# A two-layer graph attention kernel on one Trainium2 core: exponentials kept in PSUM, masked on the way to SBUF

## The chip, the cores and the metric

The kernel runs on one core of one Trainium2 chip. The metric is the device time of one execution in microseconds (us); lower is better. Engines are named as in the profile: PE (TensorE; PEld its weight loads), DVE (VectorE), ACT (ScalarE), POOL (GpSimd) and SP (SyncE, which here only issues DMAs).

## What is computed

`x` is 2048 x 256, `adj` a 2048 x 2048 matrix of zeros and ones with a full diagonal, `W_stack` holds two 256 x 512 weights. All is fp32.

```python
def _gat_layer(x, W, adj):
    proj = x @ W
    Wh, Ws = jnp.split(proj, 2, axis=-1)
    scores = Wh @ Ws.T
    a = jax.nn.softmax(scores, axis=-1) * adj
    out = a @ Wh
    out = out + x
    return jax.nn.leaky_relu(out, NEG_SLOPE)

for l in range(2):
    h = _gat_layer(h, W_stack[l], adj)      # h starts as x
out = _layernorm(x + h, axis=-1)
```

The softmax runs over whole rows of scores; the mask is multiplied in afterwards, so the row sums are those of the unmasked exponentials.

## The kernel before

Each fp32 matmul is made of three: operands are split into a rounded high part and a low rest (`_hi`, `_lo`). Rows are worked off in 16 tiles of 128 per layer, 32 in all; `g = l * T + s` numbers them through. The scores of one tile are 128 x 2048 fp32, which fill the four banks of the PSUM tensor `scores` (512 columns each, index `c`). There is only one such tensor, so the next tile's scores go into the same banks. Two further PSUM tensors of two banks each, `pv` and `tp`, take the value products and transposes.

One tile goes through these steps:

- PE, `score(l, s, b)` (L864): 24 matmuls write the four banks (L880 to L882, six for each bank).
- DVE, `maximum` and `negate_max` (L570, L575): the row maximum of each bank, then of all four.
- ACT, `exponentials` (L428): four Exp activations (L434), one for each bank, from `scores` (PSUM) into `probs` (SBUF), with the row sums into `bank_sum`.
- DVE, `mask` (L578): four `tensor_tensor` multiplications (L589) of `probs` with `adj_sb`, in place. Both inputs are in SBUF.
- SP and ACT, `move_quadrants` (L202) and `move_last_quadrants` (L438): 16 DMAs of 32 x 512 rearrange `probs` into `moved` (three of four on SP's queue, L209; one of four on ACT's, L447).
- Two tiles later DVE transposes `moved` in 32 x 32 blocks to `probsT` (L606), ACT rounds it to `probsT_hi` (L414), POOL makes `probsT_lo` (L276), and PE multiplies both with the values in `weigh` (L912, L922).
- One tile later still, the result is scaled (ACT L403), `x` is added (POOL L281, DVE L620), and the leaky ReLU follows (DVE L632). In the second layer only, POOL adds the first `x` (L286), DVE takes statistics (L638, L646), POOL makes the inverse deviation (L291 to L307), and ACT writes the normalised rows (L420).

Every engine has its own instruction stream, written out by hand; nothing is scheduled. A stream is in order, and semaphores connect the streams. PE's stream for the bulk of a layer is `score(s)`, `weigh(s-2)`, `score(s+1)`, `weigh(s-1)`, and so on. At a layer's start it is `score(0)`, projections, `score(1)`, projections, `score(2)`, a projection, `weigh(0)`, `score(3)`. DVE's `step` (L670) is: transposes of tile s-2, four maxima of tile s with the additions of tile s-3 between them, in layer two the statistics of tile s-3, then the mask of tile s. In layer two the first mask of a tile waits for those statistics (`await_statistics`, L640). ACT's `step` (L451) is: rounding of the next queries `yT_hi` (L395), `pv_lo`, in layer two the normalisation, the four roundings of tile s-2, the four exponentials of tile s, then its four DMAs, which wait for the mask. POOL's `step` (L310) is: `yT_lo` (L271), `pv_lo` plus `x` (L281), two `probsT_lo`, in layer two `resid` (L286), two more `probsT_lo`, then in layer two the four small operations.

Three waits hang on what the change touches. `exponentials` waits with each bank for `quads_moved` of the tile before (L433), since it overwrites `probs`, which the DMAs read. `score` waits with each bank for `probs_ready` (L873), the Exp that has read this bank for the last time; `queries` does so once for a whole layer (L850). `mask` waits for `probs_ready` of its own bank (L586).

Of the kernel before, what the change touches and what calls it, by code (L numbers as in the profile page):

```python
# [7 lines left out]
ALU = mybir.AluOpType  # L8
ACT = mybir.ActivationFunctionType
# [3 lines left out]
BANK = 512  # L13
BLK = 32
# [4 lines left out]
def gat_resnorm_kernel(nc: bass.Bass, x: bass.AP, adj: bass.AP, W: bass.AP, out: bass.AP):  # L19
# [27 lines left out]
    with ExitStack() as ctx:  # L47
# [3 lines left out]
        def sem(name):  # L51
            return ctx.enter_context(nc.semaphore(name))
# [67 lines left out]
        scores_ready = sem("scores_ready")  # L120
        bank_max_ready = sem("bank_max_ready")
        neg_max_ready = sem("neg_max_ready")
        probs_ready = sem("probs_ready")
        row_sum_ready = sem("row_sum_ready")
        inv_sum_ready = sem("inv_sum_ready")
        masked = sem("masked")
# [57 lines left out]
        def moves_done(g):  # L184

            return 16 * A * g + 16 * A
# [171 lines left out]
        def _(act):  # L358
# [69 lines left out]
            def exponentials(l, s, b):  # L428
                g = l * T + s
                act.wait_ge(neg_max_ready, g + 1)  # L430
                for c in range(C):
                    if not (isinstance(s, int) and g == 0):
                        act.wait_ge(quads_moved[c], moves_done(g - 1))  # L433
                    nc.scalar.activation(probs[:, c * BANK:(c + 1) * BANK], scores[:, c, :], ACT.Exp,  # L434
                                         bias=neg_max[:, b:b + 1], accum_out=bank_sum[:, b, c:c + 1]
                                         ).then_inc(probs_ready, 1)

            def move_last_quadrants(l, s, b):  # L438
                g, a = l * T + s, A - 1
# [96 lines left out]
        def _(dve):  # L536
# [41 lines left out]
            def mask(l, s, b, finishing=False):  # L578
                g = l * T + s
                dve.wait_ge(adj_loaded[b], 8 * (g - b) + 16)  # L580
                for c in range(C):
                    chunk = probs[:, c * BANK:(c + 1) * BANK].rearrange("p (m r) -> p m r", r=2 * BLK)
                    allowed = adj_sb[:, b, :].rearrange("p (m c r) -> p c m r", c=C, r=2 * BLK)[:, c, :, :]
                    if natural(l, s):
                        allowed = adj_sb[:, b, c * BANK:(c + 1) * BANK].rearrange("p (m r) -> p m r", r=2 * BLK)
                    dve.wait_ge(probs_ready, C * g + c + 1)  # L586
                    if c == 0 and l == L - 1 and finishing:
                        await_statistics(s)
                    nc.vector.tensor_tensor(chunk, chunk, allowed, ALU.mult).then_inc(masked, 1)  # L589
                    if c == 0 and l == L - 1 and finishing:  # L590
                        aggregate(1 - b)

# [192 lines left out]
        def _(pe):  # L785
# [58 lines left out]
            def queries(l, n):  # L844
# [2 lines left out]
                if l == 0 and n == 1:  # L847
                    pe.wait_ge(wT_split, 2 * L)
                if l > 0 and n < 2:
                    pe.wait_ge(probs_ready, C * l * T)  # L850
                if n >= 2:
                    pe.wait_ge(y0_stored, l * C + n - 1)
                    pe.wait_ge(y1_stored, l * C + n - 1)
# [10 lines left out]
            def score(l, s, b):  # L864
# [5 lines left out]
                    pe.wait_ge(y1_stored, (l + 1) * C)  # L870
                for c in range(C):
                    if not (isinstance(s, int) and s == 0):
                        pe.wait_ge(probs_ready, C * (g - 1) + c + 1)  # L873
                    for k in range(K):
                        if natural(l, s):
                            hi, lo = (a[:, k, c * BANK:(c + 1) * BANK] for a in (keys_hi, keys_lo))
                        else:
                            hi, lo = keys_of_bank(keys_hi, k, c), keys_of_bank(keys_lo, k, c)
                        dst = scores[:, c, :]
                        nc.tensor.matmul(dst, yT_hi[:, b, k, :], hi, start=(k == 0), stop=False)  # L880
                        nc.tensor.matmul(dst, yT_hi[:, b, k, :], lo, start=False, stop=False)  # L881
                        mm = nc.tensor.matmul(dst, yT_lo[:, b, k, :], hi, start=False, stop=(k == K - 1))  # L882
                    mm.then_inc(scores_ready, 1)
# [136 lines left out]
```

## Time and profile before

| | us |
|---|---|
| median of three runs | 438.73 (438.71 to 438.87) |
| the profiled execution | 437.71 |
| its span, first to last instruction | 435.8 |
| PE busy | 423.8 (97%) |
| DVE busy | 346.6 (80%) |
| POOL busy | 258.9 (59%) |
| ACT busy | 213.7 (49%) |

The granted TensorE clock was 0.999 of full speed over the span. The profiled execution lies 1.9 us above its own span and 1.02 us below the median of the three timed runs; durations below are from it. Four views of the profile are used. The timeline lists instructions by start time with their duration. The view of one source line gives the shortest, median and longest duration of its instructions. The chain of work that ended last is followed back from the end, each step to what released it. The table of waits names who waited for whom. A busy PE share of 97% says little by itself, since the ends of matmuls are modelled: the distance between the starts of like matmuls in neighbouring tiles is the better measure of how fast PE goes through its stream.

### The profile page before, as it was taken

To read this page: it belongs to the slowest core of one execution; us is meant where nothing else is said; L and a number is where in the kernel's file an instruction comes from. 1 tells how busy PE (TensorE), PEld (TensorE's weight loads), DVE (VectorE), ACT (ScalarE), POOL (GpSimd) and SP (SyncE) were. 2 spreads that over 40 slices of the span, in tenths; PEclk is the share of its full clock that TensorE was granted. 3 is DMA by queue.
4 is the path that set the end of the run, shared out by engine and by line. 5 is a ranking of instruction groups with operands and counts; after the bars stand their busy time and mean duration, and the time that the engine had idled before them with its cause. 6 is when DMAs were issued, how large, how long until landed. Compare 5 with 4: busy or idle time off the path is not lost.

```text
span 435.8 us, 8059 instructions
## 1 busy us (share of the span) xinstructions
PE 423.8 (97%) x2234; PEld 358.7 (82%) x2234; DVE 346.6 (80%) x626; ACT 213.7 (49%) x507; POOL 258.9 (59%) x273
## 2 busy tenths in 40 slices
PE   8999999999999999999999999999999999999994
PEld 7888888888888888888888878787888888888774
DVE  3635799989898888898544678999999999999965
ACT  4523465555454545545423355545555555555550
POOL 2110166656565656664641025888889989888882
PEclk9999999999999999999999999999999999999999
DMA  8402767676666666766400276657666666676401
GB/s 287 195 0 60 208 188 205 182 199 186 199 186 199 184 200 184 202 182 193 134 0 2 66 211 185 196 178 211 198 203 192 203 193 202 194 202 190 121 12 38
DMA packets 33399, 71.62 MB, mean 164 GB/s; under 512 B 8800, under 2 KB 12896, under 8 KB 29280
## 3 DMA queue, kind: packets, MB, share of 16 engines
q1 hardware_dynamic: 27424, 63.20, 48.4%
q10 hardware_dynamic: 5952, 8.13, 7.4%
q8 instruction: 11, 0.18, 0.2%
q14 instruction: 12, 0.10, 0.1%
HBM read 36.70 MB, written 2.10 MB: 89 GB/s over the span
## 4 chain that ended last, share of the span: by engine, by line
PE 52%; DVE 17%; POOL 12%; issue 8%; ACTq 4%; ACT 3%; DMA 1%; DVEq 1%; POOLq 1%; SPq 0%
PE pv L912 13%; DVE probs L589 10%; POOL probsT_lo L276 7%; PE scores L881 7%; PE scores L882 7%; PE scores L880 7%; PE pv L922 7%; ACTq L447 3%; POOL resid L286 2%; PE scores L858 2%; POOL pv_lo L281 2%; DVE bank_max L570 2%; PE scores L860 2%; PE scores L859 2%; DVE probsT L606 1%
## 5 line engine op out<-in xcount | busy, mean ns | idle before, releaser
L276 POOL TENSOR_TENSOR probsT_lo<-probsT,probsT_hi 128x512 fp32r<-128x512 f32 x124 | 168.4, 1385 | 3.9 <-ACT probsT_hi L414 3.9
L912 PE MATMUL pv<-wh,probsT_hi 128*128 128x512 f32 x496 | 135.0, 394 | 0.4 <-ACT probsT_hi L414 0.3
L589 DVE TENSOR_TENSOR probs<-probs,adj_sb 128x512 f32<-128x512 f32 x128 | 109.9, 905 | 19.4 <-ACT probs L434 17.2
L434 ACT ACTIVATE probs<-scores,neg_max 128x512 f32<-128x512 f32 x128 | 86.4, 688 | 75.6 <-DVE neg_max L575 75.2
L271 POOL TENSOR_TENSOR yT_lo<-yT,yT_hi 128x256 fp32r<-128x256 f32 x32 | 23.7, 741 | 131.9 <-ACT yT_hi L395 131.9
L880 PE MATMUL scores<-keys_hi,yT_hi 128*128 128x512 f32 x256 | 100.3, 392 | 1.0 <-ACT probs L434 1.0
L881 PE MATMUL scores<-keys_lo,yT_hi 128*128 128x512 f32 x256 | 100.0, 391 | 0.0
L882 PE MATMUL scores<-keys_hi,yT_lo 128*128 128x512 f32 x256 | 99.9, 390 | 0.0
L912 PEld LDWEIGHTS pv<-wh,probsT_hi 128*128 128x128 f32 x496 | 86.6, 189 | 13.7 <-issue 0.8
L922 PEld LDWEIGHTS pv<-wh,probsT_lo 128*128 128x128 f32 x512 | 76.3, 188 | 18.8 <-POOL probsT_lo L276 9.6
L570 DVE TENSOR_REDUCE bank_max<-scores 128x1 f32<-128x512 f32 x128 | 84.9, 683 | 7.6 <-PE scores L882 7.2
L922 PE MATMUL pv<-wh,probsT_lo 128*128 128x256 f32 x512 | 83.7, 285 | 1.8 <-POOL probsT_lo L276 0.8
L606 DVE STREAM_TRANSPOSE probsT<-moved 128x512 f32<-128x512 f32 x124 | 76.9, 674 | 0.0
L414 ACT CAST probsT_hi<-probsT 128x512 fp32r<-128x512 f32 x124 | 68.1, 618 | 6.3 <-DVE probsT L606 6.3
L880 PEld LDWEIGHTS scores<-keys_hi,yT_hi 128*128 128x128 f32 x256 | 48.1, 188 | 10.5 <-issue 1.2
L882 PEld LDWEIGHTS scores<-keys_hi,yT_lo 128*128 128x128 f32 x256 | 48.1, 188 | 10.3
L881 PEld LDWEIGHTS scores<-keys_lo,yT_hi 128*128 128x128 f32 x256 | 48.0, 188 | 9.1
L395 ACT CAST yT_hi<-yT 128x256 fp32r (+1 forms) x32 | 13.1, 409 | 72.2 <-PE scores L882 45.7
L281 POOL TENSOR_TENSOR pv_lo<-pv_lo,x_all 128x256 f32<-128x256 f32 x31 | 23.0, 741 | 18.5 <-ACT pv_lo L403 18.5
L434 ACT ACTIVATION_READ_ACCUMULATOR probs<-scores,neg_max 128x1 f32 x128 | 25.9, 203 | 0.0
L550 DVE TENSOR_TENSOR keys_lo<-tp,keys_hi 128x512 fp32r<-128x512 f32 x16 | 10.5, 686 | 16.9 <-ACT keys_hi L370 16.9
L557 DVE TENSOR_TENSOR wh<-pv,wh 128x512 fp32r<-128x512 f32 x16 | 10.9, 689 | 13.5 <-ACT wh L375 13.5
(85 smaller groups left out, 376.8 us busy)
## 6 DMA issues: line engine op xcount, KB each, us to landing
adj_sb<-in_adj_dram SPq DMA_DIRECT2D x32, 1024.0 KB, 5.2
moved<-probs SPq DMA_DIRECT2D x372, 64.0 KB, 2.0
moved<-probs ACTq DMA_DIRECT2D x124, 64.0 KB, 2.3
out_dram<-normed SPq DMA_DIRECT2D x16, 128.0 KB, 4.9
moved<-in_L_gnn_W_stack_dram SPq DMA_DIRECT2D x2, 512.0 KB, 6.3
x_all<-in_x_dram SPq DMA_DIRECT2D x2, 512.0 KB, 5.9
x_all<-in_x_dram SPq DMA_DIRECT2D x1, 768.0 KB, 8.1
x_all<-in_x_dram SPq DMA_DIRECT2D x1, 256.0 KB, 2.9
```

The source lines that it names most:

```text
L276: nc.gpsimd.tensor_tensor(probsT_lo[:, j, :], probsT[:, j, :], probsT_hi[:, j, :].bitcast(F32), ALU.subtract).then_inc(probsT_split, 1)
L281: nc.gpsimd.tensor_tensor(pv_lo[:, b, :], pv_lo[:, b, :], x_all[:, l, t, :], ALU.add).then_inc(pv_rest_ready, 1)
L414: nc.scalar.copy(probsT_hi[:, j, :], probsT[:, j, :]).then_inc(probsT_hi_ready, 1)
L434: nc.scalar.activation(probs[:, c * BANK:(c + 1) * BANK], scores[:, c, :], ACT.Exp, bias=neg_max[:, b:b + 1], accum_out=bank_sum[:, b, c:c ...
L570: nc.vector.tensor_reduce(bank_max[:, b, c:c + 1], scores[:, c, :], AX_X, ALU.max).then_inc(bank_max_ready, 1)
L589: nc.vector.tensor_tensor(chunk, chunk, allowed, ALU.mult).then_inc(masked, 1)
L606: nc.vector.transpose(probsT[:, j, :].rearrange("p (i a q) -> p a i q", i=JB, a=A), moved[:, b, :, (j // 2) * D:(j // 2 + 1) * D].rearrang ...
L880: nc.tensor.matmul(dst, yT_hi[:, b, k, :], hi, start=(k == 0), stop=False)
L881: nc.tensor.matmul(dst, yT_hi[:, b, k, :], lo, start=False, stop=False)
L882: mm = nc.tensor.matmul(dst, yT_lo[:, b, k, :], hi, start=False, stop=(k == K - 1))
L912: nc.tensor.matmul(pv[:, b, :], hi, wh[:, m, :], start=first and i == 0, stop=False)
L922: mm = nc.tensor.matmul(pv[:, b, 0:D], lo, wh[:, m, 0:D], start=False, stop=final and i == JB - 1)
```

## The change

`exponentials` now writes each bank's exponentials back over the scores, in the same PSUM bank. `mask` reads them there, multiplies by `adj_sb` and writes the result to `probs` in SBUF. The semaphore `probs_ready` becomes `exps_ready`. The waits follow the buffers: `probs` is now first written by `mask`, so the wait for `quads_moved` moves from ACT to DVE; a PSUM bank is now last read by `mask`, so PE's `score` and `queries` wait for `masked` instead of the Exp. The number and the order of the arithmetic instructions stay the same on every engine.

```diff
@@ exponentials (ACT)
                 for c in range(C):
-                    if not (isinstance(s, int) and g == 0):
-                        act.wait_ge(quads_moved[c], moves_done(g - 1))
-                    nc.scalar.activation(probs[:, c * BANK:(c + 1) * BANK], scores[:, c, :], ACT.Exp,
+                    nc.scalar.activation(scores[:, c, :], scores[:, c, :], ACT.Exp,
                                          bias=neg_max[:, b:b + 1], accum_out=bank_sum[:, b, c:c + 1]
-                                         ).then_inc(probs_ready, 1)
+                                         ).then_inc(exps_ready, 1)
@@ mask (DVE)
                 for c in range(C):
-                    chunk = probs[:, c * BANK:(c + 1) * BANK].rearrange("p (m r) -> p m r", r=2 * BLK)
+                    kept = probs[:, c * BANK:(c + 1) * BANK].rearrange("p (m r) -> p m r", r=2 * BLK)
+                    exps = scores[:, c, :].rearrange("p (m r) -> p m r", r=2 * BLK)
...
-                    dve.wait_ge(probs_ready, C * g + c + 1)
+                    dve.wait_ge(exps_ready, C * g + c + 1)
+                    if not (isinstance(s, int) and g == 0):
+                        dve.wait_ge(quads_moved[c], moves_done(g - 1))
                     if c == 0 and l == L - 1 and finishing:
                         await_statistics(s)
-                    nc.vector.tensor_tensor(chunk, chunk, allowed, ALU.mult).then_inc(masked, 1)
+                    nc.vector.tensor_tensor(kept, exps, allowed, ALU.mult).then_inc(masked, 1)
@@ queries (PE)
                 if l > 0 and n < 2:
-                    pe.wait_ge(probs_ready, C * l * T)
+                    pe.wait_ge(masked, C * l * T)
@@ score (PE)
                     if not (isinstance(s, int) and s == 0):
-                        pe.wait_ge(probs_ready, C * (g - 1) + c + 1)
+                        pe.wait_ge(masked, C * (g - 1) + c + 1)
```

PE's stream at the third tile of layer one (`score(0, 2)`), behind the last product of `make_m(1)`. Before:

```order
L803 MATMUL tp<-probsT_hi,probsT_lo 128x256
L880 MATMUL scores<-keys_hi,yT_hi 128x512 [waits probs_ready,yT_split]
L881 MATMUL scores<-keys_lo,yT_hi 128x512
L882 MATMUL scores<-keys_hi,yT_lo 128x512
L880 MATMUL scores<-keys_hi,yT_hi 128x512
```

The same place with the change (the file is one line longer from here on):

```order
L804 MATMUL tp<-probsT_hi,probsT_lo 128x256
L881 MATMUL scores<-keys_hi,yT_hi 128x512 [waits masked,yT_split]
L882 MATMUL scores<-keys_lo,yT_hi 128x512
L883 MATMUL scores<-keys_hi,yT_lo 128x512
L881 MATMUL scores<-keys_hi,yT_hi 128x512
```

No instruction moved; the first matmul of the tile (and of each further bank) waits for DVE's mask instead of ACT's Exp.

DVE's stream at the second tile of layer one, from the value rounding to the mask. Before:

```order
L557 TENSOR_TENSOR wh<-pv,wh 128x2x256 [waits wh_hi_ready] x2
L570 TENSOR_REDUCE bank_max<-scores 128x1 [waits scores_ready] x4
L575 TENSOR_REDUCE neg_max<-bank_max 128x1 [waits bank_max_ready]
L589 TENSOR_TENSOR probs<-probs,adj_sb 128x512 [waits probs_ready,adj_loaded1]
L589 TENSOR_TENSOR probs<-probs,adj_sb 128x512 [waits probs_ready] x3
```

With the change:

```order
L555 TENSOR_TENSOR wh<-pv,wh 128x2x256 [waits wh_hi_ready] x2
L568 TENSOR_REDUCE bank_max<-scores 128x1 [waits scores_ready] x4
L573 TENSOR_REDUCE neg_max<-bank_max 128x1 [waits bank_max_ready]
L590 TENSOR_TENSOR probs<-scores,adj_sb 128x512 [waits quads_moved0,exps_ready,adj_loaded1]
L590 TENSOR_TENSOR probs<-scores,adj_sb 128x512 [waits quads_moved1,exps_ready]
L590 TENSOR_TENSOR probs<-scores,adj_sb 128x512 [waits quads_moved2,exps_ready]
L590 TENSOR_TENSOR probs<-scores,adj_sb 128x512 [waits quads_moved3,exps_ready]
```

The four masks take one input from PSUM, and each has the wait for its bank's DMAs, which stood on ACT's four Exp before.

## Rows read from the trace of the kernel before

**Rows 1.** The page's first part: busy us of each engine, share of the span, instructions.

```profile
PE 423.8 (97%) x2234; PEld 358.7 (82%) x2234; DVE 346.6 (80%) x626; ACT 213.7 (49%) x507; POOL 258.9 (59%) x273
```

**Rows 2.** Timeline of PE, start and duration: L912 begins a weighing, L880 a tile's scores.

```profile
109.93 1.07 PE L912 MATMUL pv<-wh,probsT_hi 128*128 128x512 f32 x4
...
115.52 0.40 PE L880 MATMUL scores<-keys_hi,yT_hi 128*128 128x512 f32 x1
...
126.59 0.40 PE L880 MATMUL scores<-keys_hi,yT_hi 128*128 128x512 f32 x1
...
266.04 0.40 PE L880 MATMUL scores<-keys_hi,yT_hi 128*128 128x512 f32 x1
...
278.34 0.40 PE L880 MATMUL scores<-keys_hi,yT_hi 128*128 128x512 f32 x1
...
346.53 0.49 PE L880 MATMUL scores<-keys_hi,yT_hi 128*128 128x512 f32 x1
...
402.67 0.40 PE L880 MATMUL scores<-keys_hi,yT_hi 128*128 128x512 f32 x1
```

**Rows 3.** Chain of work that ended last, one turn in layer two: start, us, what.

```profile
342.21 0.75 POOL resid L286
...
342.98 0.44 DVE stats L638
...
343.61 1.14 DVE probs L589
...
346.37 0.69 DVE probs L589
```

**Rows 4.** Single source lines: shortest/median/longest duration in ns, first and last start.

```profile
L589 DVE TENSOR_TENSOR probs<-probs,adj_sb x128: 655/682/1809, 38.2 to 414.7; 128x512 f32<-128x512 f32 x128
```

```profile
L632 DVE SCALAR_TENSOR_TENSOR resid<-pv_sum x15: 425/501/1457, 272.4 to 427.1; 128x256 f32<-128x256 f32 x15
```

```profile
L620 DVE SCALAR_TENSOR_TENSOR pv_sum<-pv,inv_sum,pv_lo x31: 465/476/486, 64.8 to 426.6; 128x256 f32<-128x256 f32 x31
```

```profile
L557 DVE TENSOR_TENSOR wh<-pv,wh x16: 681/692/693, 12.5 to 263.6; 128x512 fp32r<-128x512 f32 x16
```

```profile
L276 POOL TENSOR_TENSOR probsT_lo<-probsT,probsT_hi x124: 1272/1299/1798, 54.0 to 421.2; 128x512 fp32r<-128x512 f32 x124
```

**Rows 5.** Timeline at the start of `score(0, 2)`, all engines.

```profile
47.22 0.69 DVE L589 TENSOR_TENSOR probs<-probs,adj_sb 128x512 f32<-128x512 f32 x1 [0.92 <-ACT probs L434]
...
47.28 0.19 PEld L880 LDWEIGHTS scores<-keys_hi,yT_hi 128*128 128x128 f32 x1
```

**Rows 6.** Timeline at the start of `score(1, 2)`, all engines.

```profile
253.45 1.29 DVE L589 TENSOR_TENSOR probs<-probs,adj_sb 128x512 f32<-128x512 f32 x2 [0.92 <-ACT probs L434]
253.46 0.19 PEld L880 LDWEIGHTS scores<-keys_hi,yT_hi 128*128 128x128 f32 x1 [1.18 <-issue]
```

**Rows 7.** Timeline of PE over the third-last and second-last weighing.

```profile
408.15 1.07 PE L912 MATMUL pv<-wh,probsT_hi 128*128 128x512 f32 x4
...
414.29 2.40 PE L891 MATMUL scores<-ident,probs 128*128 128x128 f32 x16
...
423.32 0.28 PE L914 MATMUL pv<-wh,probsT_hi 128*128 128x256 f32 x1
```

**Rows 8.** Single source lines of ACT: shortest/median/longest duration in ns.

```profile
L434 ACT ACTIVATE probs<-scores,neg_max x128: 676/689/716, 37.3 to 412.3; 128x512 f32<-128x512 f32 x128
```

```profile
L395 ACT CAST yT_hi<-yT x32: 406/408/420, 28.6 to 393.6; 128x256 fp32r x20, 128x256 fp32r<-128x256 f32 x12
```

```profile
L414 ACT CAST probsT_hi<-probsT x124: 605/619/630, 53.3 to 417.8; 128x512 fp32r<-128x512 f32 x124
```

**Rows 9.** Timeline of POOL and of PE around the first weighing that waits in layer two.

```profile
274.72 2.99 POOL L276 TENSOR_TENSOR probsT_lo<-probsT,probsT_hi 128x512 fp32r<-128x512 f32 x2
```

```profile
276.06 0.74 PE L922 MATMUL pv<-wh,probsT_lo 128*128 128x256 f32 x4 [0.27 <-POOL probsT_lo L276]
```

**Rows 10.** Table of waits, whole run: who waited for whom, us, times, longest.

```profile
ACT probs L434 <- DMA moved<-probs: 0.5, 1, 0.5
```

More of the change, by code:

```diff
@@ L122, in gat_resnorm_kernel @@
         neg_max_ready = sem("neg_max_ready")
-        probs_ready = sem("probs_ready")
+        exps_ready = sem("exps_ready")
         row_sum_ready = sem("row_sum_ready")
```

## The prediction

> **What bounds the kernel now.** I read the page's busy shares first: PE 97%, DVE 80%, POOL 59%, ACT 49% [rows 1]. That points to PE, but shares are averages over two layers with different work, so I went to PE's timeline. In layer one the scores of neighbouring tiles start 126.59 - 115.52 = 11.07 us apart, of which the weighing takes 115.52 - 109.93 = 5.59 us; PE's matmuls follow without a hole [rows 2]. So 11.07 us is what PE's stream costs when nothing holds it. In layer two, from the fifth tile (278.34) to the last (402.67) there are eleven steps in 124.33 us, 11.30 each [rows 2]. Something adds 0.23 us to each.
>
> The chain of work that ended last shows it. It is on PE through layer one. In layer two it runs through other engines in a ring: POOL's `resid`, statistics on DVE, the first mask for 1.14 us, and on to the last mask at 346.37 [rows 3]; behind that follow ACT's last DMA and `yT_hi`, then POOL's `yT_lo`, `pv_lo`, two `probsT_lo` and the next `resid`. From the start of the first mask to the end of the last is 343.61 to 347.06, 3.45 us on this ring, and the ring, 11.30, is a little longer than PE's 11.07.
>
> **The masks become shorter where POOL is busy.** The view by source line gives the mask 682 ns in the median and up to 1809 ns [rows 4]. The stretch hits DVE operations with two SBUF inputs: L632, which reads `pv_sum` twice, goes from 501 up to 1457 ns. Operations of the same kind with one input in PSUM never stretch: L620 stays within 465 to 486 ns over 31 instances, L557 within 681 to 693 over 16 [rows 4], and both run beside POOL's work too. POOL's own L276 goes from 1299 up to 1798 ns [rows 4]. I read this as one of the two waiting for the other. With its exponentials in PSUM the mask joins the group of L557, so I take 690 ns for each, always; the bounds for its fixed cost are 681 and 693. The gap between masks is then set by ACT, whose Exp takes 689 ns [rows 8]. Four masks need about 4 x 0.65 = 2.6 us and the small aggregation 0.1, 2.7 instead of 3.45; POOL's pair of `probsT_lo` beside them takes about 2.55 (twice 1.30, started slightly before the other's end) instead of 2.99 [rows 4, 9]. Those 0.75 us on the ring are three times the 0.23 that it lacks. What is late next is PE itself at 11.07.
>
> Sum for the steady part of layer two: 124.33 - 11 x 11.07 = 2.56 us gained.
>
> Just before that part, from 266.04 to 278.34 PE needs 12.30 us for a step [rows 2], 1.23 too many, because POOL's `probsT_lo` come late; the wait of 0.27 us at 276.06 is one piece [rows 9]. POOL's second pair would end at 274.72 + 2.55 = 277.27 instead of 277.71, so the next scores could begin 0.44 us earlier, at 277.9. This gain holds even though PE comes to this step later (below): the shift there eats slack, not time. Gain 0.45 us.
>
> The end: the third-last weighing runs 408.15 to 414.29, 6.14 us against 5.59, so 0.55 lost. From 414.29 to 423.32 are 9.03 us for transposes of 2.40 and a weighing of 5.59, so 1.04 lost, of which I count 0.95 [rows 7]. With the ring ahead of PE by then, I expect both losses to go. The last weighing waits for roundings on ACT and DVE that hang on a chain through POOL; I leave it as it is (bounds: between 0.5 less and 0.3 more). Gain 1.5 us.
>
> **The new wait of PE costs something at the start of each layer.** A bank of scores is free only after its mask. In steady state that is hidden: a mask's first bank in layer two ends at 344.75 [rows 3], while PE's next scores begin at 346.53 [rows 2]; in layer one there is still more room. What hides it is the weighing between two tiles' scores. At a layer's start no weighing stands there. In `score(0, 2)` PE's weights load at 47.28, just as the mask starts at 47.22 for 0.69 us [rows 5]. With the new wait they load at 47.91 plus about 0.1 of signalling, 48.0: 0.73 us late. At `score(0, 1)` a longer stretch of projections stands ahead and the same reckoning gives next to nothing. The further banks come 1.4 us apart and their masks 0.65, so they wait for nothing. Behind PE in layer one all is driven by PE, without a hole to absorb it: cost 0.75 us, plus or minus 0.2.
> In layer two the load at 253.46 coincides with the mask at 253.45 [rows 6], so PE is again 0.78 us later. There it costs nothing: PE waits for POOL afterwards, with the 1.23 us above as cover. If that cover were gone it would cost 0.78.
>
> **Exp into PSUM.** No row has ACT writing to PSUM. Nearest are its copies: 128x512 from SBUF takes 619 ns, 128x256 takes 408 [rows 8], and the Exp from PSUM 689. Without a reason for a different rate I take 689 unchanged. Bounds: 0.05 less, or, if reading and writing PSUM shared one path and each element counted twice, 2 x (619 - 408) = 422 ns more.
>
> The Trainium skill (Perfetto Trace Analysis, section Optimizing Scalar/DVE Operations) gives DVE an access overhead of about 60 ns on SBUF and 125 on PSUM, and ScalarE about 93 on SBUF and 51 on PSUM. By that rule each mask would cost 65 ns more and each Exp 42 less, and the sum would lose some 0.1 to 0.2 us more than mine at the layers' starts; the trace speaks against the first half for this shape, since the unstretched mask (682) and L557 (692) are 10 ns apart [rows 4].
>
> **The moved wait.** DVE now waits for the DMAs of the tile before. ACT's Exp waited for them once in the run, for 0.5 us [rows 10], and the mask comes 0.92 us after its Exp has started [rows 5]. What covers it is the tile's length of 11 us, against twelve DMAs on SP's queue behind a first mask. Queued behind this wait on DVE are the transposes and the next maxima. I take zero; if SP's queue grew by a microsecond or two, that would be the price.
>
> **Sum.** -2.56 - 0.45 - 1.5 + 0.75 = -3.76 us, say 3.75. On the profiled execution: 437.71 - 3.75 = 434.0. That execution lies 1.02 us under the median, so the timed median should be 438.73 - 3.75 = 435.0 us, 0.85% less.
>
> **Rivals.**
> 1. The ring shortens but does not free PE: POOL's eleven operations for a tile are in a fixed order between `yT_hi` and the shift, and the step stays at, say, 11.2 while the end keeps most of its losses. Gain 11 x 0.1 + 0.5, cost 0.75: 438.73 - 0.85 = 437.9. For it: more than half of the ring is POOL's, and only 0.44 us of that shrinks. Against: the ring lacks just 0.23.
> 2. The mask is stretched by POOL even with one input from PSUM. Then only the new wait is left: 438.73 + 0.75 = 439.5. Against it stand 47 instances of L620 and L557; for it only that none of them is this very access with strided `adj_sb`.
> 3. Slower: the Exp into its own PSUM bank costs 422 ns more, the upper bound above. Layer one pays 1.6 us at its two starts. In layer two three tiles' exponentials lie on the chain before 278, 4 x 0.42 = 1.7 each, 5 in all, of which some 0.45 is regained; the steady part still reaches 11.07 (gain 2.55), and the end gains about 1. In sum 1.6 + 4.6 - 2.55 - 1 = +2.6: 441.3. It decides from about 0.25 us more for each Exp: my gain of 3.75 is lost at some 6 us for each 0.42. For it: in-place access in one bank is shown nowhere. Against: nothing in the ACT rows depends on where it reads.
> 4. The new wait holds PE in every tile, as a slower case of layer two: it would need masks 1.8 us later than now, which only rival 3 could bring.
>
> **How the numbers follow.** Forecast 0.70, own range 433.9 to 436.4 (bounds of the end, of the start of layer two and of the 0.75). Rival 1 0.13, rival 2 0.06, rival 3 0.09, others 0.02. The range takes the forecast and rival 1: 433.7 to 438.0. A measurement can tell about 0.2% here, 0.88 us, so rival 1 lies at the border of "same": I give faster 0.79, same 0.10, slower 0.11.
>
> **What would show it.** In the profile after: the mask's longest duration near 700 ns and L276's near 1310; L880 starts 11.07 apart in layer two from the fifth tile on; no PE wait for `probsT_lo` there; a hole of about 0.7 us before `score(0, 2)` put down to the mask; PE's layer one otherwise unchanged and later by 0.75; the Exp at 0.65 to 0.69. The forecast is wrong if the Exp reads 0.9 or more, if the mask still has a tail above 1 us, or if a new hole stands before scores in the steady part.

## The result and the profile after

The changed kernel takes 433.04 us (median of 4 runs, 432.91 to 433.19), the kernel before in the same comparison 438.80 us (4 runs, 438.71 to 438.91). The ratio is 0.9867, with an interval of 0.9852 to 0.9881. That is 5.8 us faster, where 3.7 were forecast, and it lies below the lower end of the range, 433.7.

Of the page, the engines' busy times (part 1) and one of the costliest groups (part 5):

```profile
PE 419.5 (97%) x2234; PEld 360.3 (84%) x2234; DVE 330.6 (77%) x626; ACT 213.9 (50%) x507; POOL 236.8 (55%) x273
...
L881 PE MATMUL scores<-keys_hi,yT_hi 128*128 128x512 f32 x256 | 100.0, 391 | 2.1 <-DVE probs L590 2.1
```

Against [rows 1], DVE's busy time fell by 16.0 us and POOL's by 22.1; neither engine does less arithmetic. PE's share is the same 97%, so the share tells nothing of what was won. The new wait of PE stands in the group shown: 2.1 us in the whole run, where the same group waited 1.0 us for the Exp before.

The same source lines as [rows 4] and [rows 8], in the trace after:

```profile
L590 DVE TENSOR_TENSOR probs<-scores,adj_sb x128: 655/691/693, 38.4 to 410.0; 128x512 f32<-128x512 f32 x128
...
L633 DVE SCALAR_TENSOR_TENSOR resid<-pv_sum x15: 425/860/1447, 273.2 to 422.4; 128x256 f32<-128x256 f32 x15
...
L276 POOL TENSOR_TENSOR probsT_lo<-probsT,probsT_hi x124: 1272/1296/1503, 54.5 to 416.5; 128x512 fp32r<-128x512 f32 x124
...
L432 ACT ACTIVATE scores<-scores,neg_max x128: 650/662/688, 37.5 to 409.2; 128x512 f32<-128x512 f32 x128
```

The mask's longest duration went from 1809 ns to 693: the tail is gone. L276's longest fell from 1798 to 1503. L633, which still reads `pv_sum` twice from SBUF, kept its tail, and its median even rose from 501 to 860. The Exp is 27 ns shorter in the median.

That the masks waited for POOL can be read from where the long ones lie. In the trace of before, 38 of the 128 masks took over 720 ns, and each of them ran for at least 0.28 us beside an instruction of POOL on 128x256 or 128x512 elements. In the trace after, 36 masks run beside such instructions, and none of them takes over 693 ns. POOL waited too: its small operations on 128x1 elements in layer two run beside the masks, and they became shorter. First before, then after:

```profile
L291 POOL TENSOR_TENSOR var_eps<-mean_var,eps x16: 190/646/647, 278.3 to 432.2; 128x1 f32<-128x1 f32 x16
```

```profile
L291 POOL TENSOR_TENSOR var_eps<-mean_var,eps x16: 191/192/283, 278.1 to 427.5; 128x1 f32<-128x1 f32 x16
```

The same holds for L301 (633 to 192 ns in the median) and L296 (846 to 551).

PE's timeline at four places that [rows 2] and [rows 5] showed of before (start, duration, what, idle time before it): the start of `score(0, 2)`, and the first scores of the fourth, fifth and last tile of layer two.

```profile
48.25 0.19 PEld L881 LDWEIGHTS scores<-keys_hi,yT_hi 128*128 128x128 f32 x1 [0.60 <-issue]
48.28 0.47 PE L881 MATMUL scores<-keys_hi,yT_hi 128*128 128x512 f32 x1 [0.43 <-DVE probs L590]
...
267.50 0.40 PE L881 MATMUL scores<-keys_hi,yT_hi 128*128 128x512 f32 x1
...
278.79 0.40 PE L881 MATMUL scores<-keys_hi,yT_hi 128*128 128x512 f32 x1
...
400.57 0.40 PE L881 MATMUL scores<-keys_hi,yT_hi 128*128 128x512 f32 x1
```

The hole in front of `score(0, 2)` is there, released by the mask. From the fifth tile to the last are 400.57 - 278.79 = 121.78 us for eleven steps, 11.07 each, against 124.33 before. From the fourth to the fifth are 11.29 instead of 12.30.

The chain of work that ended last, cut to 340 to 350 us in layer two, is now PE alone:

```profile
by line: PE pv L913 37.0%; PE pv L923 18.9%; PE scores L883 16.1%; PE scores L882 16.0%; PE scores L881 16.0%
```

The table of waits for 270 to 395 us has, of PE's waits for POOL, one that is left. The second fence is the same window of the first trace of the kernel before: waits in us, their number, the longest.

```profile
PEld pv L923 <- POOL probsT_lo L276: 0.4, 1, 0.4
```

```profile
PEld pv L922 <- POOL probsT_lo L276: 6.1, 15, 0.7
```

The end, PE's timeline after, against [rows 7]: PE's own transposes of the last tile's `probs`, the start of the second-last weighing, and the start of the last one.

```profile
411.65 2.09 PE L892 MATMUL scores<-ident,probs 128*128 128x128 f32 x16
...
413.49 1.17 PE L913 MATMUL pv<-wh,probsT_hi 128*128 128x512 f32 x4
...
419.17 0.28 PE L915 MATMUL pv<-wh,probsT_hi 128*128 128x256 f32 x1
```

PE's first scores of each tile and the starts of the weighings cut both executions into stretches that add up to the span:

| stretch | before, us | after, us | difference | forecast |
|---|---|---|---|---|
| start to first scores of layer one | 30.72 | 30.95 | +0.23 | 0 |
| layer one, first to fifth tile | 40.51 | 40.96 | +0.45 | +0.75 |
| fifth tile to start of layer two | 165.85 | 165.85 | 0.00 | 0 |
| layer two, first to fifth tile | 41.26 | 41.03 | -0.23 | -0.45 |
| fifth to last tile, 11 steps | 124.33 | 121.78 | -2.55 | -2.56 |
| last tile's scores to the end | 33.13 | 30.53 | -2.60 | -1.50 |
| span | 435.8 | 431.1 | -4.70 | -3.75 |

The masks of the last tile, the second to the fourth of them, from DVE's timeline. First before, then after:

```profile
412.52 2.89 DVE L589 TENSOR_TENSOR probs<-probs,adj_sb 128x512 f32<-128x512 f32 x3
```

```profile
408.74 1.95 DVE L590 TENSOR_TENSOR probs<-scores,adj_sb 128x512 f32<-128x512 f32 x3
```

The executions themselves took 437.71 and 432.91 us, 4.80 apart. The medians are 5.76 apart. So two things had to be explained: 1.1 us more at the end, and about 1 us that the two traces do not have.

### The profile page after: what moved, and what is told of

Its sections match the earlier page's. It is cut to its first block, busy times and chain, and to the rows that moved or that the text cites. A ratio compares the mean times of both kernels' runs of the same rounds, so it can differ in the third digit from the quotient of the medians.

```text
span 431.1 us, 8132 instructions
## 1 busy us (share of the span) xinstructions
PE 419.5 (97%) x2234; PEld 360.3 (84%) x2234; DVE 330.6 (77%) x626; ACT 213.9 (50%) x507; POOL 236.8 (55%) x273
## 4 chain that ended last, share of the span: by engine, by line
PE 86%; DVE 6%; POOL 3%; ACT 2%; issue 1%; ACTq 0%; POOLq 0%; DVEq 0%
PE pv L913 25%; PE pv L923 13%; PE scores L881 13%; PE scores L882 13%; PE scores L883 13%; PE scores L859 2%; PE scores L861 2%; PE scores L860 2%; DVE bank_max L568 2%; ACT scores L432 2%; POOL probsT_lo L276 2%; DVE probs L590 1%; PE tp L821 1%; PE pv L841 1%; PE pv L840 1%
## 5 line engine op out<-in xcount | busy, mean ns | idle before, releaser
L276 POOL TENSOR_TENSOR probsT_lo<-probsT,probsT_hi 128x512 fp32r<-128x512 f32 x124 | 161.2, 1327 | 5.8 <-ACT probsT_hi L414 5.8
L432 ACT ACTIVATE scores<-scores,neg_max 128x512 f32<-128x512 f32 x128 | 84.4, 660 | 95.3 <-DVE neg_max L573 95.3
L568 DVE TENSOR_REDUCE bank_max<-scores 128x1 f32<-128x512 f32 x128 | 86.7, 687 | 19.7 <-PE scores L883 19.5
L590 DVE TENSOR_TENSOR probs<-scores,adj_sb 128x512 f32<-128x512 f32 x128 | 82.6, 685 | 24.3 <-ACT scores L432 23.6
L923 PEld LDWEIGHTS pv<-wh,probsT_lo 128*128 128x128 f32 x512 | 77.9, 189 | 11.6 <-POOL probsT_lo L276 1.4
L923 PE MATMUL pv<-wh,probsT_lo 128*128 128x256 f32 x512 | 81.7, 281 | 0.3 <-POOL probsT_lo L276 0.3
L432 ACT ACTIVATION_READ_ACCUMULATOR scores<-scores,neg_max 128x1 f32 x128 | 26.0, 203 | 0.0
```

Of the source, the lines that this page charges most:

```text
L276: nc.gpsimd.tensor_tensor(probsT_lo[:, j, :], probsT[:, j, :], probsT_hi[:, j, :].bitcast(F32), ALU.subtract).then_inc(probsT_split, 1)
L432: nc.scalar.activation(scores[:, c, :], scores[:, c, :], ACT.Exp, bias=neg_max[:, b:b + 1], accum_out=bank_sum[:, b, c:c + 1]).then_inc(ex ...
L568: nc.vector.tensor_reduce(bank_max[:, b, c:c + 1], scores[:, c, :], AX_X, ALU.max).then_inc(bank_max_ready, 1)
L590: nc.vector.tensor_tensor(kept, exps, allowed, ALU.mult).then_inc(masked, 1)
L923: mm = nc.tensor.matmul(pv[:, b, 0:D], lo, wh[:, m, 0:D], start=False, stop=final and i == JB - 1)
```

## The experiments

Theory A is the prediction's: the stretched masks are two-input operations that wait on POOL, and everything won comes from the mask's source. Rival B: part of it comes from the Exp's new destination or from the waits that moved. For the size of the end, A says that the masks of the end itself count; rival C says that the end is only reached with less delay (the two expectations on the last two tiles call it theory B). Unless another edit is named, each kernel is the changed one with what the diff shows.

**First set, on one chip; the kernel before took 438.37 us there (17 runs).**

The mask reads SBUF again, nothing else goes back. `probs` is set to 1.0 once at the start. The exponentials then never reach `probs`, so the output is not the reference's.

```diff
@@ mask (DVE)
-                    exps = scores[:, c, :].rearrange("p (m r) -> p m r", r=2 * BLK)
+                    exps = probs[:, c * BANK:(c + 1) * BANK].rearrange("p (m r) -> p m r", r=2 * BLK)
@@ start of POOL's program
+            nc.gpsimd.memset(probs[:], 1.0).then_inc(probs_set, 1)
```

> The changed kernel with one thing undone: the mask takes its first input from probs in SBUF again (in place), while Exp still writes over the scores in PSUM and all waits stay as changed. The masked values are then not the exponentials, so the output is not the reference's. Theory (the two-input SBUF read is what waits for POOL): the mask has its tail above 1 us again, layer two goes back to about 11.3 us a tile, and the time is that of the kernel before plus the new wait, 439.0 to 439.7 us. Rival (the gain comes from the moved waits or the faster Exp): the time stays near 433.0 and the mask's longest duration does not matter.

Measured: 438.19 us (437.42 to 440.04, 12 runs), ratio to the kernel before 1.0002 (0.9987 to 1.0017). Mask and Exp by source line, and PE's wait for POOL in the table of waits of 270 to 395 us:

```profile
L592 DVE TENSOR_TENSOR probs<-probs,adj_sb x128: 674/691/1808, 38.5 to 414.4; 128x512 f32<-128x512 f32 x128
...
L434 ACT ACTIVATE scores<-scores,neg_max x128: 648/662/685, 37.6 to 412.0; 128x512 f32<-128x512 f32 x128
```

```profile
PEld pv L926 <- POOL probsT_lo L278: 3.5, 12, 0.5
```

One operand's place brings back the tail (1808 ns), much of PE's wait for POOL (3.5 us of 6.1) and the whole time; POOL's small operation on `var_eps` is back at 646 ns in the median. The short Exp stays and saves nothing. That is theory A. For B the interval leaves at most 0.6 us. The time came out 0.8 us below the lower end of what was expected of it, 439.0. The hole at layer one's start is in this trace (17.32 us between first and third tile, 16.68 in the kernel before), and the time does not show it.

The other half undone: Exp into SBUF with its wait back on ACT, the mask still reading PSUM. It masks the raw scores, so the output is not the reference's.

```diff
@@ exponentials (ACT)
+                    if not (isinstance(s, int) and g == 0):
+                        act.wait_ge(quads_moved[c], moves_done(g - 1))
-                    nc.scalar.activation(scores[:, c, :], scores[:, c, :], ACT.Exp,
+                    nc.scalar.activation(probs[:, c * BANK:(c + 1) * BANK], scores[:, c, :], ACT.Exp,
@@ mask (DVE)
-                    if not (isinstance(s, int) and g == 0):
-                        dve.wait_ge(quads_moved[c], moves_done(g - 1))
```

> The changed kernel with the other half undone: Exp writes to probs in SBUF as before, with its waits on the DMAs, and the mask reads the raw scores in PSUM, so the output is not the reference's; PE waits for the mask. Theory: the mask's single SBUF input is enough; masks at 690 ns at most, 11.07 us a tile in layer two, 433.0 to 433.5 us. Rival (Exp's destination or its lifted waits matter): over 434.5 us, and Exp at 689 instead of 662 ns with a share in it.

Measured: 433.23 us (432.92 to 433.43, 5 runs), ratio 0.9878 (0.9859 to 0.9896), the time of the changed kernel. Its mask and Exp by source line:

```profile
L590 DVE TENSOR_TENSOR probs<-scores,adj_sb x128: 656/691/694, 38.9 to 410.3; 128x512 f32<-128x512 f32 x128
...
L434 ACT ACTIVATE probs<-scores,neg_max x128: 677/688/715, 38.0 to 409.5; 128x512 f32<-128x512 f32 x128
```

Its Exp is 26 ns longer than in place, and that costs no time that the runs can tell: the Exp's destination matters only because the mask has to find its input in PSUM.

Only the first two tiles of each layer as before, to spare PE the holes at the layers' starts.

```diff
@@ exponentials (ACT)
+                    dst = scores[:, c, :]
+                    if isinstance(s, int) and s < 2:
+                        dst = probs[:, c * BANK:(c + 1) * BANK]
+                        if g > 0:
+                            act.wait_ge(quads_moved[c], moves_done(g - 1))
@@ mask (DVE)
-                    if not (isinstance(s, int) and g == 0):
+                    if isinstance(s, int) and s < 2:
+                        exps = kept
+                    else:
                         dve.wait_ge(quads_moved[c], moves_done(g - 1))
@@ score (PE)
-                        pe.wait_ge(masked, C * (g - 1) + c + 1)
+                        done = exps_ready if isinstance(s, int) and s < 3 else masked
+                        pe.wait_ge(done, C * (g - 1) + c + 1)
```

> The changed kernel, but the first two tiles of each layer keep Exp into SBUF, the mask in place and PE's wait on Exp (POOL is idle there). Theory (the new wait costs PE 0.45 us in layer one and nothing in layer two): 432.4 to 432.7 us, no hole before score(0, 2). Rival (what PE loses there is given back before the end of layer one anyway): 433.0, unchanged. Rival (layer two's start is not covered either): 431.9 or less.

Measured: 432.54 us (431.68 to 434.55, 6 runs), ratio 0.9869 (0.9845 to 0.9894). In its trace both holes are gone: 16.68 us instead of 17.33 between first and third tile of layer one, 40.27 instead of 41.03 between first and fifth of layer two. The median lies where it was expected, but the runs scatter over 2.9 us, so whether the time follows is open.

A second look at the kernel before, unchanged:

> The kernel before, unchanged, for a second trace. The first trace had 437.71 us where the timed runs had 438.73. Theory (the ring of layer two varies from execution to execution, PE's stream does not): a profiled execution near 438.8 shows layer one as in the first trace and some 1 us more in layer two, at the ring or at the end. Rival (the first profiled execution was shorter outside its span): the span reads 435.8 again at 438.8.

Measured: one execution of 438.3 us. Its chain of waits from the start shows what differs most from the first trace: the landing of the second part of `x`. First the kernel before as first traced, then this one.

```profile
1.74 5.35 DMA x_all<-in_x_dram
```

```profile
1.74 6.82 DMA x_all<-in_x_dram
```

Here the first scores start at 31.93 us; in the first trace they start at 30.72, the earliest of all 14 traces. Behind them, this execution is 0.5 us shorter than the first (404.57 against 405.08 us). So the theory missed: the longer execution has a later start, and not a longer layer two.

**Second set, on the same chip; the kernel before took 438.87 us (19 runs).**

The changed kernel again, unchanged:

> The changed kernel, unchanged, timed again beside the kernel before on one chip. So far the changed kernel had four runs within 432.91 to 433.19 and the kernel before 437.26 to 439.65. Theory (the two traces of the kernel before differ by 1.2 us in when the second part of x lands, and by 0.6 in the ring of layer two): the changed kernel also moves by about 1 us with the landing of x, median 433.0 to 434.0, ratio 0.986 to 0.990. Rival (something outside layer two became faster for good): median 433.0, ratio 0.9867 or lower.

Measured: 433.26 us (432.88 to 434.17, 4 runs), ratio 0.9878 (0.9858 to 0.9898). The stretches repeat: 17.34 us at the start of layer one, 121.81 for the eleven steps, 30.50 from the last tile's scores on. The start of layer two takes 40.82. Time and ratio are those of the theory.

The kernel before with the changed kernel's wait on PE alone:

```diff
@@ queries and score (PE), edit of the kernel before
-                    pe.wait_ge(probs_ready, C * l * T)
+                    pe.wait_ge(masked, C * l * T)
-                        pe.wait_ge(probs_ready, C * (g - 1) + c + 1)
+                        pe.wait_ge(masked, C * (g - 1) + c + 1)
```

> The kernel before with only PE's waits changed: scores and queries wait for the mask instead of the Exp. Theory (the new wait costs one hole of 0.65 to 0.75 us at the third tile of layer one, nothing in steady state): 0.4 to 0.7 us over the kernel before. Rival (layer one gives it back, since something behind it had slack): within 0.1 us of the kernel before. Rival (it also bites in layer two): over 1 us slower.

Measured: 438.41 us (437.46 to 439.81, 12 runs), ratio 0.9991 (0.9979 to 1.0003). A miss: the trace has the hole (17.35 us between first and third tile against 16.68), the time does not. The interval ends 0.13 us above the kernel before, so a cost of 0.4 us or more is excluded. Layer one does not give the hole back in this trace: from its first to its fifth tile it takes 41.26 us, against 40.51, 40.54 and 40.67 in the three traces of the kernel before. Behind the first scores the whole execution takes 405.05 us, and those three take 404.57 to 405.4: the cost, if there is one, is smaller than that spread, and where it goes is not shown.

Only the last two tiles changed, and its mirror, all but the last two. `in_psum` chooses the Exp's destination, the mask's source and the waits that belong to them (the one in `queries` follows the same rule and is left out here).

```diff
+        def in_psum(l, s):
+            return l == L - 1 and isinstance(s, int) and s >= T - 2
@@ exponentials (ACT)
-                    nc.scalar.activation(scores[:, c, :], scores[:, c, :], ACT.Exp,
+                    dst = scores[:, c, :]
+                    if not in_psum(l, s):
+                        dst = probs[:, c * BANK:(c + 1) * BANK]
+                        if not (isinstance(s, int) and g == 0):
+                            act.wait_ge(quads_moved[c], moves_done(g - 1))
+                    nc.scalar.activation(dst, scores[:, c, :], ACT.Exp,
@@ mask (DVE)
-                    if not (isinstance(s, int) and g == 0):
+                    if not in_psum(l, s):
+                        exps = kept
+                    elif not (isinstance(s, int) and g == 0):
@@ score (PE)
-                        pe.wait_ge(masked, C * (g - 1) + c + 1)
+                        before = s - 1 if isinstance(s, int) else s
+                        pe.wait_ge(masked if in_psum(l, before) else exps_ready, C * (g - 1) + c + 1)
```

> The kernel before, with Exp into PSUM and the mask from PSUM in the last two tiles of layer two alone. The end gained 2.6 us from the start of the last scores on, where 1.5 was forecast. Theory A (the end gains because its own masks no longer wait for POOL): at least 1.5 of the 2.6 us come, 1.5 to 2.6 us under the kernel before. Theory B (the end gains because the other engines arrive there ahead of PE): under 1 us.

Measured: 436.44 us (435.92 to 438.48, 8 runs), ratio 0.9951 (0.9934 to 0.9969): 2.4 us for two tiles, as A has it.

The mirror differs in the rule alone:

```diff
-            return l == L - 1 and isinstance(s, int) and s >= T - 2
+            return not (l == L - 1 and isinstance(s, int) and s >= T - 2)
```

> The changed kernel, with Exp into SBUF and the mask in place in the last two tiles of layer two alone: the counterpart. Theory A: 1.5 to 2.6 us over the changed kernel. Theory B: under 1 us over it, since the others arrive about 2 us ahead of PE. If both runs show about half, the two causes share the end.

Measured: 434.69 us (434.46 to 435.07, 5 runs), ratio 0.9907 (0.9892 to 0.9923), 1.43 us over the changed kernel of the same set, just under what A expected. Three of its last eight masks on DVE are stretched again, the first of them here in the timeline of DVE (start, duration):

```profile
397.38 1.49 DVE L600 TENSOR_TENSOR probs<-probs,adj_sb 128x512 f32<-128x512 f32 x1 [0.57 <-ACT probs L440]
```

The end in the four kernels, from PE's timelines (us; spans of 435.83, 435.66, 432.80 and 431.11 us):

| kernel | last scores to second-last weighing | from there to the end |
|---|---|---|
| before | 14.15 | 19.01 |
| only the last two tiles | 12.92 | 18.11 |
| all but the last two | 12.92 | 18.90 |
| after | 12.92 | 17.62 |

The 1.23 us of the first column come with either cause: masks of the last two tiles, or a ring that is already ahead of PE. The 1.39 us of the second column are there only if the last two tiles' masks are short (1.28 of them go when just these are undone), and in full only if the ring was ahead too (0.90 without). So A holds behind the second-last weighing, and ahead of it A and C give the same.

**Third set, on another chip; the kernel before took 439.21 us (11 runs).** The first two test whether a mixture beats the changed kernel, now that layer one is known to win nothing. Only layer two in PSUM:

```diff
-            return l == L - 1 and isinstance(s, int) and s >= T - 2
+            return l == L - 1
```

> The changed kernel with layer one as before (Exp into SBUF, mask in place, PE waits for Exp); only layer two has the exponentials in PSUM. Theory (all of the gain is in layer two, layer one only pays for the new wait): from the first to the last scores of layer one 162.3 us as before instead of 162.8, so about 0.4 us under the changed kernel, 432.6 to 433.0. Rival (masks waiting for POOL cost layer one something too): over the changed kernel.

Measured: 433.17 us (431.97 to 433.58, 6 runs), ratio 0.9856 (0.9828 to 0.9884). All the gain that the runs can tell lies in layer two. But the expected 0.4 us for the hole did not come: the stretch up to the third tile is 16.68 us without it, and from there to the fifth 24.28 instead of 23.63. In this trace PE's weight loads wait four times for POOL's `probsT_lo` between 40 and 80 us, 1.4 us in all. The kernel before, whose layer one has the same instructions, waited there once, for 0.4 us, and took 23.83 to 24.0 us from third to fifth tile. So the 24.28 does not follow from the missing hole alone, and why it came here is open.

Layer two from its third tile on:

```diff
-            return l == L - 1 and isinstance(s, int) and s >= T - 2
+            return l == L - 1 and not (isinstance(s, int) and s < 2)
```

> As the run before it, and layer two's first two tiles also as before: PE then meets the new wait only where a weighing hides it. first_two_sbuf showed 0.94 us less behind the first scores in its trace, but its runs scattered from 431.68 to 434.55. Theory (both holes go, layer two's start keeps what it gained): 0.7 to 1.0 us under the changed kernel, 432.1 to 432.5. Rival (only layer one's hole counts): 432.7 or more.

Measured: 432.98 us (432.24 to 434.70, 5 runs), ratio 0.9862 (0.9829 to 0.9896). A miss too, and its rival's time: 16.68 and again 24.26 at the start of layer one, and 40.78 at the start of layer two. No version that was run beats the changed kernel by more than the runs can tell.

The wait that moved off ACT, put on ACT as well:

```diff
@@ exponentials (ACT)
                 for c in range(C):
+                    if not (isinstance(s, int) and g == 0):
+                        act.wait_ge(quads_moved[c], moves_done(g - 1))
                     nc.scalar.activation(scores[:, c, :], scores[:, c, :], ACT.Exp,
```

> The changed kernel with ACT's four waits for the DMAs of the tile before put back ahead of the Exp, in addition to DVE's. Theory (the lifted wait is worth nothing): within 0.2 us of the changed kernel. Rival (part of the gain comes from Exp no longer waiting for DMAs): 0.5 us or more over it.

Measured: 433.15 us (432.68 to 433.84, 6 runs), ratio 0.986 (0.9834 to 0.9887). Its stretches are those of the changed kernel to within 0.1 us, the first scores (31.96) and the start of layer two (40.80) aside. The freed ACT was worth nothing that the runs can tell.

A third look at the kernel before:

> The kernel before once more, for a third trace. Theory (its own scatter of 437.3 to 439.7 lies in the landing of x, 30.7 to 31.9 for the first scores, and in the ring, 123.3 to 125.3 us over the eleven steps): both vary again while layer one's steady part stays at 121.8 and the part from the last-but-one weighing at 19.0. Rival: the scatter lies outside the span.

Measured: one execution of 438.39 us. In its chain of waits `x` lands between the two others:

```profile
1.74 6.09 DMA x_all<-in_x_dram
```

Its step from the sixth to the seventh tile of layer two takes 12.24 us; in the first trace it is 11.86, in the second 11.20, and in the kernel with only the last two tiles changed 12.80. All other steps from the fifth tile to the last agree within 0.03 us between the first and the third trace. In the changed kernel that step takes 11.07. The theory held: `x` and the ring varied again (31.23 us to the first scores, 124.67 for the eleven steps), layer one's steady part and the end stayed at 121.8 and 19.0.

## Why the prediction was right or wrong

**The cause was right, and shown.** "The stretch hits DVE operations with two SBUF inputs": undoing only this input gave 438.19 us and the tail of 1808 ns; undoing the Exp's destination and the moved waits, but neither this input nor PE's new wait, gave 433.23. By the rule of the Trainium skill (SBUF — State Buffer, section Who interferes with whom) a DVE instruction with two SBUF inputs contends with a GpSimd instruction that reads SBUF, and one with at most one SBUF input, outside the two-port modes, does not; the trace agrees, 693 ns at the longest against 1809, and the tail of L633 (up to 1447 ns) stays where two inputs stay. One sign missed: L276's longest was put near 1310 ns and is 1503. All 23 of its instances over 1320 ns in the trace after run beside L633, the line that still has two SBUF inputs and that the forecast left out of this.

**The mask at 690 ns, the Exp at 689.** The first came out (691 in the median). The second was 27 ns too long, inside its bounds, and worth no time. The Trainium skill (Perfetto Trace Analysis, section Optimizing Scalar/DVE Operations) has ScalarE's access cheaper on PSUM and DVE's dearer; here the Exp gained 27 ns by its destination and the mask's median rose by 9, both in that direction and both less than the 42 and 65 ns that the prediction took from the page.

**The steady part of layer two** was forecast at 2.56 and measured at 2.55 us: PE was what came next, at 11.07 a step. One reading on the way to it was wrong. The row at 346.37 is the third of four masks; the timeline has the second to the fourth from 344.76 on for 2.89 us, so the four took 343.61 to 347.65, 4.04 us instead of 3.45. The forecast 2.7 us for four short masks came out (408.04 to 408.74 + 1.95, 2.65 in the last tile). So the masks gave up 1.4 us in a tile and not 0.75. In the steady part this could not show, since PE was already the bound.

**The end was mis-sized, and this is the larger of two steps that failed: 1.5 forecast, 2.60 measured.** Three terms make it up. The third-last weighing went from 6.14 to 5.59 us, as forecast (0.55). For the stretch from PE's transposes to the start of the last weighing I wrote "9.03 us for transposes of 2.40 and a weighing of 5.59, so 1.04 lost, of which I count 0.95"; it fell by 1.51, to 7.52. The weighing came down to 5.68; the mistake was to take the 2.40 of a row of sixteen transposes as their work. That row held waiting for masks as well. Before, the last tile's masks ended at 412.52 + 2.89 = 415.41, when the transposes had been under way since 414.29; after, they ended at 410.69, ahead of the transposes at 411.65. So the transposes and the start of the weighing are 413.49 - 411.65 = 1.84 us apart, against 416.82 - 414.29 = 2.53. And "the last weighing waits for roundings on ACT and DVE that hang on a chain through POOL; I leave it as it is": from 423.32 to the end of the span were 12.48 us, from 419.17 are 11.93, so 0.55 more, just past the bound of 0.5. This last part needs both the short masks of the last two tiles and the ring ahead of PE: it stays at 12.5 us in the kernel without the former and at 12.4 in the one without the latter. The second-last weighing needs the short masks alone (6.39 us without them, 5.68 with them in either kernel).

**The new wait: 0.75 forecast, 0.45 net.** The hole was found where forecast, 0.65 us in layer one. It was wrong that "behind PE in layer one all is driven by PE, without a hole to absorb it": the third to the fifth tile take 23.63 us instead of 23.83. Before, PE's weight loads waited 0.4 us in the first weighing of layer one for POOL's `probsT_lo`; after, PE comes later, that wait is gone, and from the start of this weighing to the next scores are 5.61 us instead of 5.87. From first to fifth tile, the seven traces with the hole have 40.96 to 41.26 us, five of those without it 40.48 to 40.67, and the two mixtures of the third set 40.94 and 40.96; the size of the cost is no better known than that. In layer two the hole of 0.78 us vanished in the cover, as forecast: the fourth tile's scores start 1.46 us later than before (267.50 against 266.04), the fifth's 0.45.

**The start of layer two: 0.45 forecast, 0.23 in this trace.** The other traces of the kernel before have 41.24 and 40.91 there, the other one of the changed kernel 40.82, so by the pair it is 0.1 to 0.4. The traces do not tell it better than that.

**The moved wait** was taken at zero, and no row of the table of waits over the whole run has DVE waiting for the DMAs of `moved`. Putting the wait on ACT as well changed nothing either.

**The other step that failed is the last one of the sum:** "That execution lies 1.02 us under the median, so the timed median should be 438.73 - 3.75". With the forecast difference from trace to trace, the profiled execution would have come to 433.96, and it was 432.91, so 1.05 us are the terms above (0.95 by the table of stretches, and 0.1 outside the span). The other 0.9 is this step. Either miss alone would have left the time inside the range, at 433.9 or 434.1 us; the two together took it to 433.04. It carried the distance between one execution and the median over to the changed kernel, as if it were fixed. The changed kernel's execution lies 0.13 us under its median. Two parts of the distance are seen. `x` landed 0.7 to 1.5 us earlier in the first trace than in the other two, which can happen to either kernel; the changed kernel's first scores started at 30.95 and 31.49 us in its two traces. And the step from the sixth to the seventh tile of layer two took 11.2 to 12.8 us where no slack covers it, while in the changed kernel it took 11.07 in both traces. The kernel before passes this delay on: its eleven steps took 124.33, 123.71 and 124.67 us with 11.86, 11.20 and 12.24 for this one. Each of the three traced executions of the kernel before, 437.71, 438.30 and 438.39 us, lies below the median of the runs beside it, so none of the longer ones was traced. That the rest of the difference is of this kind fits, and is not shown.

Rival 1 and 2 fell with the steady part at 11.07 and the mask's tail; rival 3 with the Exp at 662 ns; rival 4 with two waits for masks in the whole run, 2.1 us together, both at a layer's start.

## What to carry to other kernels

Where two engines seem to wait on each other for access, look at the shortest, median and longest duration of each source line beside those of like operations with another operand's place. Here the tail, not the median, named the cause, and moving one operand removed it without touching the work. It paid only where the stretched instructions lay on the path that bounds the time: layer one had such masks too and gained nothing. The duration of a grouped row on a waiting stretch is not its work; take the same row from a stretch in which nothing waits. And the distance between one profiled execution and the median belongs to the kernel that was measured, so it goes into the range and not as a constant into the sum. That a change which gives slack to a ring also removes scatter is not shown: two of the kernels with the ring ahead of PE still scattered over 2.5 and 2.9 us.

## What the runs showed that was not expected

- An Exp in place in PSUM takes 660 to 662 ns in the median for 128x512, into SBUF 687 to 689, in all traces.
- The waiting was on both sides, and very small instructions had it too: POOL's `var_eps` on 128x1 elements took 646 ns in the median with the mask on two SBUF inputs (before, and again with the mask alone put back) and 189 to 192 ns with one from PSUM.
- The waiting does not vanish for those who still have two SBUF inputs: L633's median went from 501 to 860 ns, and all 16 of its instances over 700 ns run beside POOL's L276, while PE kept its 11.07 us a step.
- The same DMA of `x`, issued at 1.74 us each time, took 5.35, 6.82 and 6.09 us in three executions of one program.
- The step from the sixth to the seventh tile of layer two, the second one in the first pass through layer two's loop, took 11.2 to 12.8 us in kernels without slack there, with the following steps alike to 0.03 us in the two traces compared. What holds it up was not settled.
